# Expert rows of a mixture-of-experts layer: TensorE transposes replaced by permuted rows in DRAM, four loads and one VectorE block transpose

## The chip, the cores and the metric

The kernel runs on one core of one Trainium2 chip. The metric is the device time of one execution in microseconds. Three runs of the kernel before gave 649.6 us as their median (649.25 to 651.03).

## What is computed

Two residual layers over x (4 x 512 tokens, 512 channels, float32), in this order:

```
y  = bidirectional decaying scan over time (numerator / denominator), gated by a sigmoid of x
x  = x + moe(y)            # shared SwiGLU network + the one expert (of 8) that the router picks per token
y1 = the same scan with other weights, gated by the new x
x  = x + w2 . gelu(w1 . y1)   # activations and weights quantized (8-bit rows, ternary weights)
```

In the expert part each token's row y, times the router's score, goes through silu(y @ gate[e]) * (y @ up[e]) and then @ down[e], with 512 x 512 matrices. Everything is float32 up to the second network.

## The kernel before

**Stages.** The scans run over 32 chunks (128 channels x 512 time steps): chunks 0 to 15 for layer 0, chunks 16 to 31 for layer 1. A loop over z = 0 to 20 runs chunks 0 to 18 beside the router and the shared network (16 tiles); at its end tokens are scattered by expert into the DRAM tensor slot_rows, 23 slots of 128 rows (NS = 23). A second loop over s = 0 to 22, called rounds here, runs one expert slot per round and, in rounds 0 to 12, one of the chunks 19 to 31. After it comes the second network, 16 tiles.

**A round on TensorE (PE)**, in order (L1134 to L1147): the gate product of slot s+1 (e_gate, 4 matmuls of 128x512 float32, each as two instructions, L1085), the transposes of one quotient chunk (r_tr; two chunks in rounds 2 and 3, none after round 13), the transposes of slot s's hidden rows (e_h), the transposes of slot s+2's input rows (e_in), the up product of slot s+1 (e_up, L1085), the down product of slot s (e_down, L1127). All transposes are recorded at L971; four of them make one call.

**A round on VectorE (DVE)** (L1372 to L1383): scans of chunk n = s + 19 (two forward L1230 and L1233, one 2-column instruction L1236, two backward L1239 and L1241), the addition that completes the denominator (L1247), gate_t of slot s+1 (L1277), reciprocal (L1251), hidden of slot s+1 (L1294), quotient (L1270). For chunks 0 to 15 the addition of the denominator is on GpSimd (L580), for 16 to 31 on DVE (L1247).

**A round on ScalarE (ACT)** (L867 to L890): o_copy and store of slot s-1 (L775, L777), the exponentials of chunk n+1, gate_tanh (L725), r_out (L784), he_copy (L768), xe_copy of slot s+2 (L759: PSUM to xeT), xe_load of slot s+4 (L753: a DMA issued by ACT), source of chunk n+1 (L706), and weight rounding (ternary).

**A round on GpSimd (POOL)** (L652 to L668): sources of chunk n+1 (L568, waits for ACT's source), numerator of chunk n (L585), the load of a chunk, bonus of chunk n+1 (L574), guards of chunk n+2 (L560, L561), an indirect DMA that adds x, and loads of weights of the second network (two a round up to round 6).

SyncE (SP) issues the expert weights, 3 matrices of 1 MB per expert, when the buffers are read out. Each engine's order is written out by hand; only semaphores tie them.

**Around the change.** In step z = 19 ACT issues xe_load(0) and xe_load(1), copies two tiles of the shared network out of PSUM (L742), then waits for e_in(0) and e_in(1) with xe_copy(0) and xe_copy(1), issues xe_load(2) and xe_load(3), and only then comes to the exponentials and the source of chunk 18. On PE the tail of the shared network is interleaved:

```
down(NT - 4, NT - 3)
pe.wait_ge(s_sq, 1)
e_in(0)
down(NT - 2)
e_in(1)
down(NT - 1)
```

Of the kernel before, what the change touches and what calls it, by code (L numbers as in the profile page):

```python
# [10 lines left out]
ACT = mybir.ActivationFunctionType  # L11
AX = mybir.AxisListType

P = 128
# [29 lines left out]
def build(nc, x, xt, ft, cond, pvec, router, shared_w, expert_w, w1t, w2t, out, slot_rows, slot_out):  # L44
    B, KC, _, T = xt.shape
    C = KC * P
# [7 lines left out]
    NT = B * TQ  # L54
# [11 lines left out]
    x_rows = x.rearrange("b t c -> (b t) c")  # L66
    out_v = out.rearrange("b (q p) c -> (b q) p c", p=P)
    rows_v = slot_rows.rearrange("(s p) c -> s p c", p=P)
    moe_v = slot_out.rearrange("(s p) c -> s p c", p=P)
    f_v = ft.rearrange("b k p t -> (b k) p t")  # L70
    xt_v = xt.rearrange("b k p t -> (b k) p t")
# [36 lines left out]
    with ExitStack() as ctx:  # L108
# [3 lines left out]
        def sem(name):  # L112
            return ctx.enter_context(nc.semaphore(name))
# [140 lines left out]
        s_rms = sem("s_rms")  # L254
        s_wl = [sem("s_wl0"), sem("s_wl1"), sem("s_wl2")]
        s_xe = [sem("s_xe0"), sem("s_xe1")]
        s_xetr = sem("s_xetr")
        s_xeT = sem("s_xeT")
        s_ehtr = sem("s_ehtr")
        s_ehT = sem("s_ehT")  # L260
# [258 lines left out]
        def _(pool):  # L519
# [132 lines left out]
            for s in range(NS):  # L652
                n = chunk_at(STEPS_A + s)
                if n is not None:
                    if n + 1 < 2 * NCH:
                        sources(n + 1)
                    numerator(n)
                    if n + 3 < 2 * NCH:
                        k_load(n + 3)
                    if n + 1 < 2 * NCH:  # L660
                        bonus(n + 1)
                    if n + 2 < 2 * NCH:
                        guards(n + 2)
                if s < NCH - 2:
                    for m in [s] if s < NCH - 4 else [2 * s - 12, 2 * s - 11]:
                        add_x(m)
                for u in units_of(s + 1):
                    unit_load(u)  # L668
# [22 lines left out]
        def _(act):  # L691
# [52 lines left out]
            def ytok_copy(t):  # L744
                act.wait_ge(s_ytr, t + 1)
                act.wait_ge(s_score, t // 4 + 1)
                a_(ytok[:, t * C:(t + 1) * C], YPS[:, :], ACT.Copy, scale=score[:, t:t + 1]
                   ).then_inc(s_ytok, 1)

            def xe_load(s):  # L750
                if s >= 2:
                    act.wait_ge(s_xetr, s - 1)
                act.dma_start(xe[:, s % 2], rows_v[s]).then_inc(s_xe[s % 2], 16)  # L753

            def xe_copy(s):
                act.wait_ge(s_xetr, s + 1)
                if s >= 2:
                    act.wait_ge(s_u, NT + s - 1)
                a_(xeT[:, s % 2].rearrange("p k t -> p (k t)"), XPS[:, :], ACT.Copy).then_inc(s_xeT, 1)  # L759

            def he_copy(s):
                act.wait_ge(s_ehtr, s + 1)
# [49 lines left out]
            for z in range(STEPS_A):  # L812
                n, k = chunk_at(z), z - FIRST
                nxt = n + 1 if n is not None and n != NCH - 1 else NCH if z == NCH else None
                c = k % 4
                done = k // 4 * 4
                if z == NCH + 3:
                    act.wait_ge(s_scat, 16 * NT)
                    act.wait_ge(s_stat, NU)
                    xe_load(0)  # L820
                    xe_load(1)
                    down_copy(NT - 4)
                    down_copy(NT - 3)
                    xe_copy(0)
                    xe_copy(1)
                    xe_load(2)
                    xe_load(3)
                if 4 <= k < NT and c == 0:
                    down_copy(k - 2)
                if c in (1, 2) and 0 <= k < NT:  # L830
                    gate_tanh(k)
                if k == NT - 2:
                    gate_tanh(k + 1)
                if nxt is not None:
                    exps(nxt)
                    source(nxt)
                if 3 <= k < NT - 1 and c == 3:
                    down_copy(done)
                    down_copy(done + 1)
                if 4 <= k < NT - 4 and c == 0:  # L840
                    down_copy(k - 1)
                for i in squares_in(z) if z < NCH else ():
                    squares(i)
                if 0 <= k < NT and c == 0:
                    logit_copy(k // 4)
                    if k == NT - 4:
                        down_copy(k - 1)
                    gate_tanh(k)
                if z + 1 < NCH:
                    gates(z + 1)  # L850
                if 0 <= k < NT and c == 0:
                    scores(k // 4)
                for t in ytok_tiles(k) if 0 <= k < NT and c < 3 else ():
                    ytok_copy(t)
                if 0 <= k < NT - 4 and c == 2:
                    gate_tanh(k + 1)
                    for t in ytok_tiles(k + 1):
                        ytok_copy(t)
                if z == NCH + FIRST:
                    down_copy(NT - 2)  # L860
                    down_copy(NT - 1)
                if z == NCH + 2:
                    act.wait_ge(s_sq, 1)
                    a_(wq[:, :, 1:2], wq[:, :, 0:1], ACT.Sqrt).then_inc(s_sq, 1)
            gate_tanh(NT)

            for s in range(NS):  # L867
                n = chunk_at(STEPS_A + s)
                if s == NS - 1:
                    he_copy(s)  # L870
                if s:
                    o_copy(s - 1)
                if n is not None and n + 1 < 2 * NCH:
                    exps(n + 1)
                if s + 1 < NS:
                    gate_tanh(NT + s + 1)
                for j in ratios_of(s)[0:1]:
                    r_out(j)
                if s < NS - 1:
                    he_copy(s)  # L880
                if s + 2 < NS:
                    xe_copy(s + 2)
                for j in ratios_of(s)[1:]:
                    r_out(j)
                if s + 4 < NS:
                    xe_load(s + 4)
                if n is not None and n + 1 < 2 * NCH:
                    source(n + 1)
                for u in units_of(s):
                    ternary(u)  # L890
# [72 lines left out]
        def _(pe):  # L963
# [16 lines left out]
                    pe.wait_ge(s_rev, j)  # L980
                four(YPS, lambda q: yslot[:, j % 8, q * P:(q + 1) * P], ident[:], s_rtr)

            def e_in(s):
                pe.wait_ge(s_xe[s % 2], 16 * (s // 2 + 1))
                if s >= 1:
                    pe.wait_ge(s_xeT, s)
                else:
                    pe.wait_ge(s_pos, 1)
                four(XPS, lambda q: xe[:, s % 2, q * P:(q + 1) * P], ident[:], s_xetr)

            def down(*tiles):

                for m in tiles:
# [80 lines left out]
                    else:  # L1074
                        down(4 * b + 2)
            down(NT - 4, NT - 3)
            pe.wait_ge(s_sq, 1)
            e_in(0)
            down(NT - 2)
            e_in(1)  # L1080
            down(NT - 1)

            def e_product(m_, ps, done, at, s):
                for k in range(KC):
# [49 lines left out]
            for s in range(NS):  # L1134
                if s + 1 < NS:
                    e_gate(s + 1)
                for j in ratios_of(s)[0:1]:
                    r_tr(j)
                if s < NS - 1:
                    e_h(s)  # L1140
                if s + 2 < NS:
                    e_in(s + 2)
                for j in ratios_of(s)[1:]:
                    r_tr(j)
                if s + 1 < NS:
                    e_up(s + 1)
                e_down(s)  # L1147
# [66 lines left out]
        def _(dve):  # L1214
# [6 lines left out]
            def scans(n):  # L1221
# [15 lines left out]
                if n >= 1:  # L1237
# [2 lines left out]
                                      ALU.mult, ALU.add).then_inc(s_hd, 1)  # L1240
                v_.tensor_tensor_scan(both[:, 1, ::-1], d.to_broadcast([P, W]), fwd[:, 1, ::-1], 0.0,  # L1241
                                      ALU.mult, ALU.add).then_inc(s_hn, 1)
                if n < NCH:
                    return
                dve.wait_ge(s_exp, n + 1)
                dve.wait_ge(s_hd, n + 1)
# [33 lines left out]
            def hidden(k):  # L1280
                b, c, s = k // 4, k % 4, k - NT
                dve.wait_ge(s_gt, k + 1)
                dve.wait_ge(s_u, k + 1)
                if s < 0:
                    dst = shT[:, b % 2, c, :]
                    if b >= 2:
                        dve.wait_ge(s_down, 4 * (b - 1))
                else:
                    dst = hE[s % 2]
                    if s >= 2:  # L1290
                        dve.wait_ge(s_ehtr, s - 1)
                    else:
                        dve.wait_ge(s_zero, 16 * (NS + 1 + E - 1))
                v_.scalar_tensor_tensor(out=dst, in0=gt1, scalar=0.5, in1=UPS[k % 2 if s < 0 else 0][:, :],  # L1294
                                        op0=ALU.mult, op1=ALU.mult).then_inc(s_h, 1)

            def logits(b):
                t = slice(4 * b, 4 * b + 4)
# [30 lines left out]
            for z in range(STEPS_A):  # L1329
# [22 lines left out]
                if ks[1:]:  # L1352
                    gate_t(ks[1])
                    hidden(ks[1])
                if n is not None and z >= NCH:
                    quotient(n)
                if z == NCH + 1:
# [13 lines left out]

            for s in range(NS):  # L1372
                n = chunk_at(STEPS_A + s)
                if n is not None:
                    scans(n)
                if s + 1 < NS:
# [147 lines left out]
```

## Time and profile before

| | |
|---|---|
| median of three runs | 649.6 us |
| the profiled execution | 650.89 us |
| its span | 649.2 us |
| mean granted TensorE clock | 0.984 |
| busy PE / DVE / ACT / POOL | 570.5 / 471.0 / 344.4 / 337.1 us |

A "busy" engine executes an instruction that the trace records; the span is from the first to the last of them. The profiled execution took 650.89 us, 1.69 us more than its span. The rounds of the expert loop lie between about 245 us and 518 us of the span.

### The profile page before, as it was taken

How to read it: one execution, taken by the hardware profiler on the slowest of the kernel's cores; microseconds unless marked ns; L12 is line 12 of the kernel's file. 1: busy time of each engine (PE TensorE's matmuls, PEld its weight loads, DVE VectorE, ACT ScalarE, POOL GpSimd, SP SyncE). 2: the span in 40 equal slices, each digit the busy share in tenths (PEclk: the TensorE clock that was granted, in tenths of full speed). 3: DMA queues.
4: the chain of work that ended last, by engine and by line, in shares of the span. 5: the costliest groups of instructions: out<-in, count | busy, mean ns of one | idle time of the engine just before them, and what ended most of it. 6: DMA issues, size and time to landing. Idle time of an engine off the chain costs nothing.

```text
span 649.2 us, 7197 instructions
## 1 busy us (share of the span) xinstructions
PE 570.5 (88%) x1843; PEld 268.7 (41%) x1854; DVE 471.0 (73%) x604; ACT 344.4 (53%) x565; POOL 337.1 (52%) x330
## 2 busy tenths in 40 slices
PE   0008999999999978999999999999999877999996
PEld 0004444445445433444544545544444332444443
DVE  4897997997966666999998999401111078999983
ACT  5254745646532223656657523246551369899872
POOL 5886674865753735777767674601104843433200
PEclk9999999999999979899999999999999969999999
DMA  6546466364402732366667974976413954766753
GB/s 231 175 139 237 162 206 215 113 225 149 130 16 76 253 125 97 111 203 190 187 167 239 290 227 143 326 274 206 131 48 58 172 103 81 121 147 122 152 116 114
DMA packets 75734, 105.15 MB, mean 162 GB/s; under 512 B 43504, under 2 KB 43632, under 8 KB 72240
## 3 DMA queue, kind: packets, MB, share of 16 engines
q1 hardware_dynamic: 59440, 67.98, 34.4%
q0 software_dynamic: 9488, 24.39, 15.7%
q10 hardware_dynamic: 6768, 12.32, 5.5%
q8 instruction: 18, 0.29, 0.2%
q14 instruction: 20, 0.16, 0.1%
HBM read 72.43 MB, written 22.54 MB: 146 GB/s over the span
## 4 chain that ended last, share of the span: by engine, by line
PE 62%; DVE 11%; issue 10%; POOL 9%; ACT 4%; DMA 3%; POOLq 0%; ACTq 0%; DVEq 0%
PE bank L1085 20%; PE bank L1127 11%; PE bank L1197 7%; PE bank L1163 7%; PE bank L971 4%; PE bank L1065 4%; PE bank L1000 4%; DVE both L1251 3%; PE bank L1048 3%; POOL both L580 2%; DVE fwd L1230 2%; POOL both L585 2%; DVE fwd L1233 2%; POOL slot_rows L619 2%; DMA wexp<-in_expert_w_dram 1%
## 5 line engine op out<-in xcount | busy, mean ns | idle before, releaser
L1085 PE MATMUL bank<-wexp,work 128*128 x368 | 167.2, 598 | 2.8 <-issue 1.9
L1251 DVE RECIPROCAL both<-both 128x512 f32<-128x512 f32 x32 | 107.1, 3348 | 7.9 <-POOL both L580 7.9
L1085 PEld LDWEIGHTS bank<-wexp,work 128*128 128x128 f32 x368 | 68.8, 192 | 82.3 <-issue 82.3
L568 POOL TENSOR_TENSOR src<-src,kT 128x512 f32<-128x512 f32 x32 | 40.6, 1269 | 96.5 <-ACT src L706 87.5
L1127 PE MATMUL bank<-wexp,work 128*128 x184 | 82.7, 592 | 0.0
L1277 DVE SCALAR_TENSOR_TENSOR work<-work,bank 128x512 f32<-128x512 f32 x39 | 26.6, 681 | 75.0 <-ACT work L725 74.9
L1163 PE MATMUL bank<-region,wexp 128*128 128x512 bf16 x250 | 60.5, 391 | 5.5 <-ACT wexp L906 3.9
L1048 PE MATMUL bank<-region,wexp 128*128 128x512 f32 x128 | 59.6, 609 | 0.0
L1197 PE MATMUL bank<-region,wexp 128*128 128x512 bf16 x251 | 57.3, 379 | 1.8 <-DVE wexp L1432 1.6
L1065 PE MATMUL bank<-region,wexp 128*128 128x512 f32 x128 | 57.6, 592 | 0.0
L725 ACT ACTIVATE work<-bank 128x512 f32<-128x512 f32 x39 | 23.2, 594 | 64.6 <-PE bank L1085 37.2
L1127 PEld LDWEIGHTS bank<-wexp,work 128*128 128x128 f32 x184 | 34.9, 190 | 43.5 <-issue 43.5
L697 ACT ACTIVATE ex<-ex 128x512 f32<-128x512 f32 x32 | 20.1, 629 | 56.7 <-POOL ex L560 53.1
L1015 PE MATMUL bank<-region,rw 128*32 128x512 f32 x32 | 5.1, 718 | 50.6 <-DVE region L1270 50.5
L1000 PE MATMUL bank<-wexp,region 128*128 128x512 f32 x96 | 45.7, 625 | 0.0
L585 POOL TENSOR_TENSOR both<-both,kT 128x512 f32<-128x512 f32 x32 | 42.4, 1326 | 6.3 <-DVE both L1241 6.3
L912 ACT ACTIVATE wexp<-wexp,magic,sc 128x1024 f32<-128x1024 f32 x32 | 39.4, 1235 | 11.2 <-DVE sc L1417 11.2
L775 ACT ACTIVATE work<-bank 128x512 f32<-128x512 f32 x23 | 13.7, 595 | 59.6 <-PE bank L1127 59.6
L906 ACT ACTIVATE wexp<-bank,rsc 128x512 f32<-128x512 f32 x64 | 42.1, 677 | 4.7 <-PE bank L1163 4.7
L685 POOL TENSOR_TENSOR wexp<-wexp,ytok 128x512 f32<-128x512 f32 x12 | 15.2, 1270 | 52.2 <-ACT wexp L900 52.2
L1408 DVE TENSOR_REDUCE sc<-wexp 128x1 f32<-128x1024 f32 x32 | 38.8, 1212 | 4.8 <-ACT wexp L906 4.8
L674 POOL DMA_INDIRECT resid<-slot_out,pos x16 | 25.5, 1595 | 31.3 <-SPq L476 26.7
(160 smaller groups left out, 1019.3 us busy)
## 6 DMA issues: line engine op xcount, KB each, us to landing
wexp<-in_expert_w_dram SPq DMA_DIRECT2D x24, 1024.0 KB, 7.1
slot_rows<-work SPq DMA_DIRECT2D x24, 256.0 KB, 3.8
work<-slot_rows ACTq DMA_DIRECT2D x23, 256.0 KB, 4.0
slot_out<-work ACTq DMA_DIRECT2D x23, 256.0 KB, 4.6
kT<-in_ft_dram SPq DMA_DIRECT2D x19, 256.0 KB, 2.6
tx<-in_xt_dram SPq DMA_DIRECT2D x16, 256.0 KB, 3.0
work<-in_w1t_dram SPq DMA_DIRECT2D x16, 256.0 KB, 3.2
work<-in_w2t_dram SPq DMA_DIRECT2D x16, 256.0 KB, 3.8
```

The costliest lines, as they stand in the source:

```text
L568: g.tensor_tensor(out=src[:, 1], in0=src[:, 0], in1=kT[:, n % 3], op=ALU.mult).then_inc(s_pre, 1)
L585: g.tensor_tensor(out=h_num, in0=h_num, in1=kT[:, n % 3], op=ALU.add).then_inc(s_num, 1)
L906: a_(gel[:, t % 2, j * 512:(j + 1) * 512], HPS[j][:, :], ACT.Gelu, scale=rsc1[:, t:t + 1]).then_inc(s_gelu, 1)
L912: a_(gel[:, a, h * 1024:(h + 1) * 1024], gel[:, a, h * 1024:(h + 1) * 1024], ACT.Identity, scale=sc[:, a, 6:7], bias=magic[:, 0:1]).then_i ...
L1000: mm(down_bank(m)[:, :], shT[:, m // 4 % 2, j, m % 4 * P:(m % 4 + 1) * P], wsh[:, 2, j, :], start=j == 0, stop=False)
L1048: last = mm(GPS[k % 2][:, :], wsh[:, 0, j, c * P:(c + 1) * P], yb[:, j, :], start=j == 0, stop=j == KC - 1)
L1065: last = mm(UPS[k % 2][:, :], wsh[:, 1, j, c * P:(c + 1) * P], yb[:, j, :], start=j == 0, stop=j == KC - 1)
L1085: last = mm(ps[:, :], xeT[:, s % 2, k, :], wexp[:, bass.ds(at + (m_ * KC + k) * F, F)], start=k == 0, stop=k == KC - 1)
L1127: last = mm((DPS if s < NS - 1 else YPS)[:, :], left[:, j, :], wexp[:, bass.ds(at + (2 * KC + j) * F, F)], start=j == 0, stop=j == KF - 1)
L1163: last = mm(HPS[j][:, :], q1T[:, t % 2, k, :], w1T[:, k, j * 512:(j + 1) * 512], start=k == 0, stop=k == KC - 1)
L1197: last = mm(OPS[t % 2][:, :], q2T[:, t % 2, g, :], w2T[:, g, :], start=g == 0, stop=g == KG - 1)
L1251: v_.reciprocal(h_den, h_den).then_inc(s_rec, 1)
```

## The change

The rows are written to slot_rows with their channels permuted (within a row, position i*128 + k*32 + r holds channel k*128 + i*32 + r). Each slot is loaded by four DMAs, one per 32 partitions, each with runs of 128 floats. A VectorE transpose of 32x32 blocks then gives xeT directly, in SBUF. e_in on PE and xe_copy on ACT are gone. The denominators of chunks 20 to 31 are added on GpSimd; DVE keeps those of chunks 16 to 19. xe_load(2) and xe_load(3) move from step z = 19 to step z = 20.

```diff
+    parts_v = slot_rows.rearrange("(s j r) (i q) -> s i r j q", j=4, r=32, i=4)
@@ GpSimd, round s
                     if n + 1 < 2 * NCH:
                         sources(n + 1)
+                    if n >= NCH + 4:
+                        denominator(n)
                     numerator(n)
@@ ScalarE
-                a_(ytok[:, t * C:(t + 1) * C], YPS[:, :], ACT.Copy, scale=score[:, t:t + 1]
+                a_(ytok[:, t * C:(t + 1) * C].rearrange("p (i k r) -> p k i r", i=4, k=KC),
+                   YPS[:, :].rearrange("p (k i r) -> p k i r", k=KC, i=4), ACT.Copy, scale=score[:, t:t + 1]
                    ).then_inc(s_ytok, 1)
 
             def xe_load(s):
                 if s >= 2:
-                    act.wait_ge(s_xetr, s - 1)
-                act.dma_start(xe[:, s % 2], rows_v[s]).then_inc(s_xe[s % 2], 16)
-
-            def xe_copy(s):
-                act.wait_ge(s_xetr, s + 1)
-                if s >= 2:
-                    act.wait_ge(s_u, NT + s - 1)
-                a_(xeT[:, s % 2].rearrange("p k t -> p (k t)"), XPS[:, :], ACT.Copy).then_inc(s_xeT, 1)
+                    act.wait_ge(s_xeT, s - 1)
+                for i in range(4):
+                    act.dma_start(xe[32 * i:32 * i + 32, s % 2].rearrange("p (j q) -> p j q", j=4), parts_v[s, i]
+                                  ).then_inc(s_xe[s % 2], 16)
@@ ScalarE, step z = 19
-                    xe_copy(0)
-                    xe_copy(1)
-                    xe_load(2)
-                    xe_load(3)
@@ ScalarE, step z = 20
                 if z == NCH + FIRST:
+                    xe_load(2)
+                    xe_load(3)
                     down_copy(NT - 2)
                     down_copy(NT - 1)
@@ ScalarE, round s
                     he_copy(s)
-                if s + 2 < NS:
-                    xe_copy(s + 2)
@@ TensorE, before the rounds
             down(NT - 4, NT - 3)
-            pe.wait_ge(s_sq, 1)
-            e_in(0)
-            down(NT - 2)
-            e_in(1)
-            down(NT - 1)
+            down(NT - 2, NT - 1)
@@ TensorE, round s
                     e_h(s)
-                if s + 2 < NS:
-                    e_in(s + 2)
@@ VectorE, end of the scans of a chunk (before the denominator's addition)
-                if n < NCH:
+                if not NCH <= n < NCH + 4:
                     return
@@ VectorE
+            def rows_turned(s):
+
+                dve.wait_ge(s_xe[s % 2], 64 * (s // 2 + 1))
+                if s >= 2:
+                    dve.wait_ge(s_u, NT + s - 1)
+                v_.transpose(xeT[:, s % 2].rearrange("p k (j r) -> p j k r", j=4),
+                             xe[:, s % 2].rearrange("p (j k r) -> p j k r", j=4, k=KC)).then_inc(s_xeT, 1)
@@ VectorE, step z = 19, between the reciprocal and the quotient
+                if k == NT - 1:
+                    rows_turned(0)
+                    rows_turned(1)
@@ VectorE, first in round s
+                if s + 2 < NS:
+                    rows_turned(s + 2)
```

## Rows read from the trace of the kernel before

**Rows 1.** Stretches: start:end, length, busy of each engine, PE clock, DMA share, GB/s

```profile
350.00:400.00 50.00, 50.00 (x153) 24.82 (x152) 49.42 (x43) 22.44 (x38) 33.36 (x30) 1.00 0.70 221
400.00:450.00 50.00, 50.00 (x148) 24.36 (x147) 15.17 (x17) 18.97 (x31) 15.21 (x16) 1.00 0.80 254
...
234.00:240.00 6.00, 6.00 (x11) 2.90 (x12) 5.45 (x4) 0.60 (x1) 0.00 (x0) 0.50 0.00 1
```

**Rows 2.** Chain of waits, in order of time: start, us, what; rounds 2 to 16

```profile
288.07 3.71 PE bank L1085 x8
301.52 3.69 PE bank L1085 x8
...
371.45 3.44 PE bank L1085 x8
381.75 1.31 PE bank L971 x12
383.06 3.44 PE bank L1085 x8
...
440.25 3.44 PE bank L1085 x8
451.43 3.44 PE bank L1085 x8
```

**Rows 3.** Timeline of one round: start, us, engine, line, out<-in, [idle before <-releaser]

```profile
370.67 0.68 ACT L784 ACTIVATE ytok<-bank,osh 128x512 f32<-128x512 f32 x1
371.24 0.60 ACT L768 ACTIVATE work<-bank 128x512 f32<-128x512 f32 x1
371.50 0.33 ACTq L753 DMA_DIRECT2D work<-slot_rows  x1
371.50 0.67 DVE L1247 TENSOR_TENSOR both<-both,ex 128x512 f32<-128x512 f32 x1
371.72 0.61 ACT L759 ACTIVATE work<-bank 128x512 f32<-128x512 f32 x1
372.19 0.74 ACT L706 ACTIVATE src<-ex,cee 128x512 f32<-128x512 f32 x1
372.68 3.35 DVE L1251 RECIPROCAL both<-both 128x512 f32<-128x512 f32 x1
373.02 1.26 POOL L568 TENSOR_TENSOR src<-src,kT 128x512 f32<-128x512 f32 x1 [3.26 <-ACT src L706]
374.25 1.27 POOL L585 TENSOR_TENSOR both<-both,kT 128x512 f32<-128x512 f32 x1
...
376.43 1.27 POOL L574 TENSOR_TENSOR kT<-ex,kT 128x512 f32<-128x512 f32 x1
376.49 1.77 DVE L1270 SCALAR_TENSOR_TENSOR region<-both 128x512 f32<-128x512 f32 x1
```

**Rows 4.** Timeline of the passage from the shared network to round 0

```profile
230.14 0.81 ACTq L753 DMA_DIRECT2D work<-slot_rows  x2
...
233.98 1.08 PE L971 MATMUL bank<-ident,work 128*128 128x128 f32 x4 [3.61 <-issue]
...
241.50 0.60 ACT L759 ACTIVATE work<-bank 128x512 f32<-128x512 f32 x1 [5.80 <-PE bank L971]
...
245.58 1.26 POOL L568 TENSOR_TENSOR src<-src,kT 128x512 f32<-128x512 f32 x1 [12.46 <-ACT src L706]
...
248.15 0.69 DVE L1270 SCALAR_TENSOR_TENSOR region<-both 128x512 f32<-128x512 f32 x1 [8.67 <-POOL both L585]
...
251.92 1.22 DVE L1230 TENSOR_TENSOR_SCAN fwd<-bank,src 128x512 f32<-128x512 f32 x1
...
258.86 1.09 PE L971 MATMUL bank<-ident,work 128*128 128x128 f32 x8 [3.20 <-DVE work L1294]
...
260.51 5.37 PE L1085 MATMUL bank<-wexp,work 128*128 x8 [0.56 <-issue]
...
262.75 1.21 DVE L1230 TENSOR_TENSOR_SCAN fwd<-bank,src 128x512 f32<-128x512 f32 x1
```

More of the change, by code:

```diff
@@ L256, in build @@
         s_xe = [sem("s_xe0"), sem("s_xe1")]
-        s_xetr = sem("s_xetr")
         s_xeT = sem("s_xeT")
@@ L981, in r_tr @@
                 four(YPS, lambda q: yslot[:, j % 8, q * P:(q + 1) * P], ident[:], s_rtr)
[L983 to L989, printed above, removed]
             def down(*tiles):
```

## The prediction, written before the changed kernel ran

> **What bounds the kernel now.** I read the busy time by stretches first. Between 350 and 400 us PE is busy 50.00 of 50 us and DVE 49.42; between 400 and 450 us, where the chunks are done, PE alone is full and DVE has 15.17 us of work [rows 1]. So in the rounds a change is worth what it takes from PE, as long as DVE keeps up, and DVE has nearly nothing to spare in rounds 0 to 12. The chain of waits says the same: from round 4 on it consists of PE pieces alone. Its period, from one up product to the next, is 383.06 - 371.45 = 11.61 us with a chunk and 451.43 - 440.25 = 11.18 us without [rows 2]. Twelve transposes take 1.31 us, 0.109 us each; two products of eight instructions and the down product, at 3.44 us each, make the rest. Between the up products at 288.07 and 301.52 it is 13.45 us: rounds 2 and 3 have two calls of r_tr, with a wait for ACT's copy between [rows 2].
>
> DVE's own cycle, where PE does not hold it, is 262.75 - 251.92 = 10.83 us [rows 4].
>
> The second place is the passage into round 0, read in the timeline. PE sits 3.61 us until the first slot's rows have landed, then works at the lower level, 1.2 GHz: the stretch 234 to 240 us has a granted clock of 0.50 [rows 1, 4]. Meanwhile ACT waits 5.80 us for e_in(1), which stands behind down(14) on PE, and the source of chunk 18 stands behind that copy. So POOL idles 12.46 us, and DVE 8.67 us before its quotient [rows 4]. Then DVE's lateness comes back: PE waits 3.20 us for hidden(0), and its next product takes 5.37 us in place of 3.44, at a low clock again [rows 4].
>
> **The parts, in a round.** (a) e_in goes: 4 x 0.109 = 0.44 us of PE per round. (b) xe_copy goes from ACT: 372.19 - 371.72 = 0.47 us from start to start [rows 3]. (c) Three more DMA issues on ACT: two in a row took 0.81 us, so 0.41 each; four take 1.64 where one stood [rows 3, 4]. Behind them wait ACT's source(n+1), and POOL's sources(n+1). With the copy gone, the source starts at 371.24 + 0.1 + 1.64 = 373.0 in the frame of that round, 0.8 us later than now. The loads themselves are issued two rounds ahead of their use; with four transfers of 64 KB in place of one of 256 KB a landing of even twice the present 4 us is hidden. (d) The transpose on DVE. No row shows one. The nearest are one-pass instructions on the same 128x512 floats: 0.67 us (addition, L1247), and above them 1.22 (a scan) and 3.35 (the reciprocal) [rows 3, 4]. It only moves elements once, so I take 0.65 us, nearest to the addition, and keep 0.3 and 3.35 as ends. It stands first in DVE's round, where xeT is needed a whole round later, so only DVE's throughput pays. (e) The denominator leaves DVE, -0.6 us, and costs POOL 1.27 us (as L585). DVE's cycle is thus 10.83 - 0.6 + 0.65 = 10.9 us, under PE's new 11.17. POOL's round has an idle of 3.26 us in it [rows 3] and takes 1.27 more.
>
> The Trainium skill, in its page Vector Engine (DVE) Microarchitecture Reference (section The reshape front-end and per-opcode configuration), says that the 32x32 transpose sustains one element per cycle and lane; at the 0.96 GHz that the Trainium skill gives in VectorE: DVE Perf Modes (section Specifications), that is an estimate of 0.53 us plus a fixed part, and the sum by it would be the one below.
>
> (f) The wait that is new. POOL does sources(n+1) ahead of denominator(n), and sources(n+1) waits for ACT's source. So the reciprocal, which now starts at 372.68, must wait: source 373.0, sources 373.8 to 375.1 (1.23 between the starts of L568 and L585), denominator to 376.35 [rows 3]. That is 3.7 us later. It closes a loop: quotient(s-1), r_tr(s), e_h(s), he_copy(s), four issues, source, sources, denominator, reciprocal 3.35, hidden 0.6, quotient 0.6. From he_copy at 371.24 it comes to a quotient done at 380.9; the transposes after the next gate product started at 381.75, so these at 381.75 - 11.61 = 370.14, and the next r_tr is due 11.17 us later, at 381.3 [rows 2]. So the loop just fits, with 0.4 us to spare, and PE still sets the pace. What can push it over: the quotient at present takes 1.77 us, from 376.49 to 378.26, beside POOL's bonus that ends at 377.70 [rows 3]. It looks held until POOL's instruction is over. The SBUF — State Buffer page of the Trainium skill (section Who interferes with whom) says so: a DVE instruction with two SBUF inputs is blocked by a GpSimd instruction that reads SBUF, and one with a single input is not. By that rule the transpose runs free and the trace agrees on the quotient. After the change POOL's guards (two single-input instructions) lie where the quotient comes, so I add a mean of 0.2 us. Nine rounds (4 to 12) at 11.35: 9 x (11.61 - 11.35) = **-2.3 us** (bounds: -4.0 if the loop fits, 0 at 11.6).
>
> Rounds 13 to 20, eight without chunks: 8 x 0.44 = **-3.5 us**. Nothing there competes; this term holds unless something off PE ends last, and the chain has only PE there [rows 2].
>
> **The parts, in the passage.** ACT issues eight DMAs from 230.14, to 233.4, then two copies of 0.6 to 234.6. PE's down(14) waits for the first of them, so PE idles as long as now and starts at about 234.0, at the low clock again; 16 instructions take until 243.9, and the gate product starts there, 0.8 us earlier than now. The large effect is on the chunk: with both xe_copies gone the source of chunk 18 needs, after the copies, the 245.58 - 241.50 - 0.6 = 3.5 us that it needs now; POOL starts at 238.1 instead of 245.58. DVE's reciprocal ended at 248.15 - 8.67 = 239.5; two transposes to 240.8; the quotient to 241.5; then the 251.92 - 248.84 = 3.1 us of small work that lie before the scan now, and the scan of chunk 18 starts at 244.6, 7.3 us earlier [rows 4]. In step z = 20 ACT pays eight more issues: source(19) behind the first scan to 246.6, issues to 249.9, copies and tanh to 251.6, gate_t and hidden(0) to 253.0, where it now releases PE at 258.86, so -5.8. The next DVE round starts at 262.75 - 5.8 + 0.65 = 257.6, so -5.15. PE comes to e_h(0) at 243.9 + 24 x 0.43 + 0.44 = 254.6, no longer waits for hidden(0), and has no low clock in the next product: it would be 7 us ahead there. But hidden(1) comes out of DVE's round, only 5.15 us ahead, and PE waits for it some 1.5 us. With e_in gone from that round PE is ahead by 5.15 + 0.44 = **-5.5 us**. In rounds 2 and 3 (13.45 us) PE waits for ACT between its two calls of r_tr, and e_in lies beside that wait: **0**.
>
> The permuted write of ytok: ACT has a strided write in r_out, 0.68 us against 0.60 for the plain copy [rows 3]; 16 x 0.08 on ACT, with slack: **0** (bound +1.3 on the path).
>
> Sum: -5.5 - 2.3 - 3.5 = -11.3. The profiled execution took 650.9 us, so its successor 639.6; it was 1.3 us above the median of the runs, which so comes to **638.3 us**.
>
> **The rivals.** *B: the new loop sets the pace.* If the issues take more than 0.41 us each, or the quotient is held each round, the nine rounds take 11.6 to 12.2 us. At 12.1 they cost +4.4 where I have -2.3: 645. For it: DVE at 49.42 of 50, and only 0.4 us to spare. Against: the DVE sum of 10.9. *C: the early gain does not arise.* The four transfers land late (HBM reads of 512 B runs at the very moment the rows were scattered), or rows_turned, standing ahead of the quotient, waits for them. Each us that they land after 239.5 delays the passage; with -1 in place of -5.5, 642.8. Against: 230.14 to 233.98 is 3.8 us now, and there are 6 us of cover from the last issue. *D, slower than before: the transpose costs like the reciprocal.* At 3.35 us DVE's round is 13.6 us; rounds 4 to 12 cost 9 x (13.6 - 11.61) = +17.9, and the two turns in the passage take 2 x 2.7 = 5.4 from its gain; with -5.5 + 5.4 - 3.5 + 17.9 that is +14.3: 664. It decides from a transpose of about 2.1 us on, where 9 x (10.25 + 2.1 - 11.61) = 6.7 and 2 x 1.45 = 2.9 in the passage use up the 5.5 and 3.5. For it: nothing shows its price. Against: the reciprocal is an iterated operation, and moves nothing. *E:* PE gains all its time, loop fits: -5.5 - 4.0 - 3.5 - 1 = 635.6.
>
> The Trainium skill's page SBUF — State Buffer also says (Summary: rules for kernel authors) to move a DMA-bound transfer by one DMA over 128 partitions, not several; no row here has a slot loaded in parts. By that rule rival C gains weight, the terms being the same.
>
> **Chances.** Forecast and E together 0.63 (635 to 641), B 0.17 (641 to 647), C 0.11 (641 to 644), D 0.06 (over 650), something else with no gain 0.03. The range 634.0 to 645.5 holds about 0.8 to 0.85. A change under 0.3% (1.9 us) can't be told from none. Faster 0.88, same 0.04, slower 0.08.
>
> **What would show it.** The transpose's row on DVE near 0.65 us and unblocked; no L971 for xe, chain of PE pieces with a period of 10.74 us after 410 us; in rounds 4 to 12 a period between 11.2 and 11.6; reciprocal released by POOL's denominator, right behind sources; ACT's four issues in 1.6 us; the first scan of chunk 18 near 244.6, PE's idle before e_h(0) gone and a smaller one before e_h(1). I am wrong if DVE's round is over 11.6 us, or the scan of chunk 18 comes later than 248 us.

## The result: 0.46% faster, where 1.7% were forecast

The changed kernel takes 646.93 us (median of 17 runs, 645.78 to 648.36); the kernel before took 649.87 us in as many runs beside it. The ratio is 0.9954, with a 95% interval of 0.9942 to 0.9967: 3 us gained where 11.3 were forecast, and outside the stated range. The profiled execution took 646.32 us, its span is 644.6 us, 4.6 less than before. The rest of this section reads those 4.6 us.

First the stretches of the changed kernel (start:end, length, busy of PE, PE's weight loads, DVE, ACT, POOL, granted PE clock, DMA share, GB/s), which answer to [rows 1]:

```profile
350.00:400.00 50.00, 47.99 (x136) 22.71 (x135) 45.20 (x41) 20.34 (x33) 37.66 (x35) 1.00 0.68 208
400.00:450.00 50.00, 49.04 (x136) 23.08 (x135) 19.35 (x24) 17.75 (x28) 15.50 (x17) 1.00 0.88 272
```

PE was full there; now it idles 2 us of 50, and DVE, which was to be the tight one, idles too. Something that is neither engine's work has come in. The chain of waits of the changed kernel (start, us, what), up products of rounds 8 to 15, answers to [rows 2]:

```profile
356.80 3.69 PE bank L1068 x8
...
368.23 3.44 PE bank L1068 x8
...
378.53 0.87 PE bank L966 x8
379.41 1.06 issue
380.47 3.69 PE bank L1068 x8
...
391.90 3.44 PE bank L1068 x8
...
403.08 0.96 issue
404.04 3.70 PE bank L1068 x8
...
415.47 3.44 PE bank L1068 x8
...
426.21 3.43 PE bank L1068 x8
...
436.95 3.44 PE bank L1068 x8
```

(L1068 is a gate or an up product, L966 a transpose.) Periods alternate: 11.43, 12.24, 11.43, 12.14, 11.43, and from 426.21 on they are 10.74, as forecast. The eight transposes are the right ones, 0.87 us; what is new is a piece of 1 us called "issue", time in which PE waits for nothing that the profile shows, ahead of every other up product. The same two rounds in the timeline, with [idle before <-releaser], answer to [rows 3]:

```profile
368.46 0.60 ACT L767 ACTIVATE work<-bank 128x512 f32<-128x512 f32 x1
368.62 1.51 ACTq L757 DMA_DIRECT2D work<-slot_rows  x3
370.23 0.72 ACT L708 ACTIVATE src<-ex,cee 128x512 f32<-128x512 f32 x1 [1.17 <-issue]
371.04 1.27 POOL L568 TENSOR_TENSOR src<-src,kT 128x512 f32<-128x512 f32 x1 [2.89 <-ACT src L708]
372.26 1.26 POOL L580 TENSOR_TENSOR both<-both,ex 128x512 f32<-128x512 f32 x1
373.56 3.35 DVE L1232 RECIPROCAL both<-both 128x512 f32<-128x512 f32 x1 [1.75 <-POOL both L580]
377.38 0.81 DVE L1251 SCALAR_TENSOR_TENSOR region<-both 128x512 f32<-128x512 f32 x1
378.37 0.60 PE L966 MATMUL bank<-ident,region 128*128 128x128 f32 x4
378.81 0.60 PE L966 MATMUL bank<-ident,work 128*128 128x128 f32 x4
380.47 3.69 PE L1068 MATMUL bank<-wexp,work 128*128 x8 [1.06 <-issue]
...
388.67 0.68 DVE L1251 SCALAR_TENSOR_TENSOR region<-both 128x512 f32<-128x512 f32 x1
390.87 0.60 PE L966 MATMUL bank<-ident,region 128*128 128x128 f32 x4
391.30 0.60 PE L966 MATMUL bank<-ident,work 128*128 128x128 f32 x4
```

The quotient ends at 378.19 and its transposes start at 378.37: just in time, PE's array loses nothing there. But PE's sequencer, the part of PE that steps through its instruction list, stood at that wait. My reading, which e1 tests, is that what it has to do next, two register reads from SBUF for the up product (its place in wexp and its weights' count), began only then. The product starts 2.1 us after the transposes' start, where the two calls of transposes cover 0.87. One round later the quotient ends at 389.35, 1.5 us ahead of its transposes, and there is no gap: the gap delayed PE by about 1 us, so the next quotient is early again. Hence the alternation. The gaps follow the leads in all of rounds 5 to 13: the five quotients that ended 0.05 to 0.40 us ahead of their transposes were followed by a gap of 0.40 to 1.06 us before the up product (the one of 0.54 us, at 344.28, the profile puts down to the DMA of expert weights), the four that ended 0.97 us or more ahead by none.

The second place is the passage, answering to [rows 4]:

```profile
229.59 3.77 ACTq L757 DMA_DIRECT2D work<-slot_rows  x8
...
234.15 7.61 PE L987 MATMUL bank<-wexp,region 128*128 128x512 f32 x12 [4.50 <-ACT resid L744]
...
237.74 1.27 POOL L568 TENSOR_TENSOR src<-src,kT 128x512 f32<-128x512 f32 x1 [5.32 <-ACT src L708]
238.70 1.24 DVE L1283 STREAM_TRANSPOSE work<-work 128x512 f32<-128x512 f32 x2
...
243.32 10.46 PE L1068 MATMUL bank<-wexp,work 128*128 x24
...
243.87 1.21 DVE L1211 TENSOR_TENSOR_SCAN fwd<-bank,src 128x512 f32<-128x512 f32 x1
...
266.95 0.66 PE L966 MATMUL bank<-ident,work 128*128 128x128 f32 x4 [1.56 <-DVE work L1275]
268.46 5.39 PE L1068 MATMUL bank<-wexp,work 128*128 x8 [0.85 <-issue]
```

POOL's idle of 12.46 us is 5.32, the scan of chunk 18 starts at 243.87 (forecast 244.6), PE's idle before e_h(0) is gone, and the smaller one before e_h(1) is 1.56 us. Then comes what I had not: 0.85 us of "issue" behind it, and a product that takes 5.39 us instead of 3.44, at a granted clock of 0.68 (268.4 to 273.7 us).

### The profile page after: what moved, and what is told of

Read it like the earlier page. It is cut to its first block, busy times and chain, and to the rows that moved or that the text cites. A ratio compares the mean times of both kernels' runs of the same rounds, so it can differ in the third digit from the quotient of the medians.

```text
span 644.6 us, 7059 instructions
## 1 busy us (share of the span) xinstructions
PE 561.0 (87%) x1751; PEld 257.6 (40%) x1762; DVE 471.6 (73%) x615; ACT 335.1 (52%) x542; POOL 351.2 (54%) x342
## 4 chain that ended last, share of the span: by engine, by line
PE 64%; DVE 11%; issue 10%; POOL 8%; ACT 4%; DMA 2%; ACTq 1%; POOLq 0%; DVEq 0%
PE bank L1068 22%; PE bank L1110 11%; PE bank L1178 8%; PE bank L1144 7%; PE bank L1052 4%; PE bank L987 4%; DVE both L1232 3%; PE bank L1035 3%; PE bank L966 3%; POOL both L580 2%; DVE fwd L1211 2%; POOL slot_rows L619 2%; DVE fwd L1214 1%; POOL src L568 1%; DMA wexp<-in_expert_w_dram 1%
## 5 line engine op out<-in xcount | busy, mean ns | idle before, releaser
L1068 PE MATMUL bank<-wexp,work 128*128 x368 | 167.6, 599 | 7.3 <-issue 6.8
L1068 PEld LDWEIGHTS bank<-wexp,work 128*128 128x128 f32 x368 | 68.7, 192 | 87.8 <-issue 87.8
L727 ACT ACTIVATE work<-bank 128x512 f32<-128x512 f32 x39 | 23.1, 593 | 57.9 <-PE bank L1068 31.3
L580 POOL TENSOR_TENSOR both<-both,ex 128x512 f32<-128x512 f32 x28 | 35.4, 1265 | 11.2 <-DVE both L1220 11.2
L574 POOL TENSOR_TENSOR kT<-ex,kT 128x512 f32<-128x512 f32 x32 | 40.7, 1271 | 0.6
```

What stands on the lines that cost most here:

```text
L580: g.tensor_tensor(out=h_den, in0=h_den, in1=ex[:, n % 2, 1], op=ALU.add).then_inc(s_den, 1)
L1068: last = mm(ps[:, :], xeT[:, s % 2, k, :], wexp[:, bass.ds(at + (m_ * KC + k) * F, F)], start=k == 0, stop=k == KC - 1)
```

## The experiments

All ratios are to the kernel before, run on the same chip, with 95% intervals. The changed kernel itself stands at 0.9954.

**e1: the register reads made early.** Theory 1 against theory 2, as the expectation states them.

```diff
+            def e_up_ready(s):
+                return e_weights(s), pe.value_load(tabi[0:1, 0, s:s + 1], min_val=16, max_val=16 * E)
-            def e_up(s):
-                at = e_weights(s)
-                e_loaded(s, 1)
+            def e_up(s, ready):
+                at, loaded = ready
+                pe.wait_ge(s_wl[1], loaded)
                 pe.wait_ge(s_h, NT + s)
@@ round s
                     e_gate(s + 1)
+                    ready = e_up_ready(s + 1)
                 for j in ratios_of(s)[0:1]:
                     r_tr(j)
```

> The changed kernel, with the two register reads that e_up(s+1) needs (its address in wexp and its weights' count) made on PE's sequencer right after the gate product, ahead of the waits of r_tr and e_h; nothing else differs. Theory 1 (register reads laid bare): the 6.8 us of idle that the changed kernel shows in 7 gaps of 0.8 to 1.6 us before an up product are the reads from SBUF that PE's sequencer can only begin once the late quotient has let r_tr go; moved ahead they are covered by the gate product. Gaps before the up products under 1.5 us in sum, mean period of rounds 7 to 12 from 11.8 down to 11.2 to 11.4 us, time about 642 to 643 us, ratio to the kernel before 0.988 to 0.990. Theory 2 (the loop quotient - r_tr - e_h - four issues - sources - denominator - reciprocal is itself 11.8 us long): the idle moves in front of r_tr and the period stays 11.8, time 646 to 647, ratio 0.995.

Measured: 641.9 us, ratio 0.9874 (0.9851 to 0.9897). The only edit is where two reads stand, and the 6.8 us of "issue" in front of gate and up products are gone from PE's list of waits. Lines of its timeline, from rounds 1, 2, 3, 7 and 10:

```profile
266.58 0.66 PE L966 MATMUL bank<-ident,work 128*128 128x128 f32 x4 [2.11 <-DVE work L1279]
267.07 3.60 PE L1068 MATMUL bank<-wexp,work 128*128 x8
...
280.93 0.63 PE L966 MATMUL bank<-ident,region 128*128 128x128 f32 x4 [2.52 <-ACT ytok L783]
281.39 3.60 PE L1068 MATMUL bank<-wexp,work 128*128 x8
...
295.33 5.30 PE L1068 MATMUL bank<-wexp,work 128*128 x8
...
346.00 0.59 ACT L767 ACTIVATE work<-bank 128x512 f32<-128x512 f32 x1
...
346.80 3.70 PE L1113 MATMUL bank<-wexp,work 128*128 x8 [1.47 <-issue]
...
376.87 0.60 PE L966 MATMUL bank<-ident,region 128*128 128x128 f32 x4
377.30 0.60 PE L966 MATMUL bank<-ident,work 128*128 128x128 f32 x4
377.74 3.60 PE L1068 MATMUL bank<-wexp,work 128*128 x8
```

Between transposes and product nothing is left, and from round 8 on all periods with a chunk are 11.17 or 11.18 us. Nor do the quotients come earlier: in rounds 5 to 7 and 9 to 12 they end 0.16 to 0.32 us ahead of their transposes, as those with a gap did in the changed kernel, and no gap follows. Theory 1 holds, theory 2 falls: the loop through ACT, POOL and DVE is not longer than PE's own round.

Not all of the 6.8 us is won. PE's waits for ACT's r_out in rounds 2 and 3 grow from 1.0 to 4.7 us, and the product behind the second of them, a pause of 2.13 us, takes 5.30 us. Round 7 takes 13.66 us. The 1.47 us of "issue" in it, ahead of the down product, are not register reads by these rows: ACT's he_copy, which that product needs, ends at 346.59, 0.2 us before it, and ACT had waited 5.8 us for weights of the second network. With that round the mean of the nine periods from 308.20 us on is 11.45 us.

The product behind e_h(1) runs at full rate, after an idle of 2.11 us. In the changed kernel it was 1.56 us and then 0.85 of "issue", and the product was slow. e2 (1.96 and then 0.85 us) has it slow too, e7 and e10 (2.10 and 2.12 us, reads early) at full rate. That the added 0.85 us brought the low clock fits these runs but is not shown apart from the rest.

**e2: the transposes alone**, all late denominators back on DVE.

```diff
-                    if n >= NCH + 4:
-                        denominator(n)
-                if not NCH <= n < NCH + 4:
+                if n < NCH:
                     return
```

> The changed kernel with all denominators of chunks 16 to 31 on DVE, as before the change: the transposes alone. If the late reciprocal (3.6, 1.8 us of idle on DVE until POOL's denominator) is what makes the quotient late and PE wait, then without it DVE's round is 10.83 + 0.65 = 11.5 us, no row of reciprocal waits for POOL, and rounds 4 to 12 take 11.5 us where they take 11.8: 2 to 3 us faster than the changed kernel, ratio to the kernel before 0.990 to 0.992. If the reciprocal's wait is harmless, DVE's load of 11.5 us makes it the same or slower than the changed kernel: ratio 0.995 to 0.998.

Measured: 641.68 us, ratio 0.9881 (0.9847 to 0.9915). No reciprocal waits for POOL in the rounds; of the nine periods from round 4 on, the first five are 11.17 to 11.18 us and the others 11.44 to 11.79, a mean of 11.36. So without POOL's part of the change it is 5 us faster than with it, where 2 to 3 were expected. DVE's larger load bites late, when its lead is used up: the quotient ends 5.3 us ahead of its transposes in round 4, and 0.4 in round 10.

**e3: the denominator ahead of sources(n+1) on POOL.**

```diff
-                    if n + 1 < 2 * NCH:
-                        sources(n + 1)
                     if n >= NCH + 4:
                         denominator(n)
+                    if n + 1 < 2 * NCH:
+                        sources(n + 1)
```

> The changed kernel with POOL's denominator(n) ahead of sources(n+1), so that it waits for DVE's scan and not for ACT's source. Theory 2 with theory 1 behind it: the loop through ACT's four issues is cut, the reciprocal waits 0.5 us at most, the quotient comes 1.5 to 2 us earlier, r_tr never stands, the gaps before the up products of rounds 4 to 12 go, period 11.2 us: time about 642 to 643, ratio 0.988 to 0.990. If something else is late (sources and so the next scans, 1.3 us later on POOL): period 11.6 or more, ratio 0.993 to 0.997.

Measured: 641.93 us, ratio 0.9892 (0.9852 to 0.9931).

**e4: ACT's source ahead of the load issues.**

```diff
-                if s + 4 < NS:
-                    xe_load(s + 4)
                 if n is not None and n + 1 < 2 * NCH:
                     source(n + 1)
+                if s + 4 < NS:
+                    xe_load(s + 4)
```

> The changed kernel with ACT's source(n+1) ahead of the four load issues of slot s+4. The four issues take 1.77 us between he_copy and source; behind the source they leave the loop, which becomes 1.7 us shorter. If the four issues are the term that closes the loop: reciprocal 1.7 us earlier, gaps of rounds 4 to 12 gone, period 11.2, ratio 0.988 to 0.990, as with the denominator first. If the place of the denominator alone matters, as in the changed kernel: ratio 0.995.

Measured: 642.23 us, ratio 0.9885 (0.9856 to 0.9913). In e3 the period is 11.17 to 11.18 us from round 4 on, in e4 also but for two: 12.95 us from round 7 to 8, where the quotient is 0.54 us late for PE and 0.79 of "issue" follow, and 11.27 behind it. The "issue" before gate and up products falls from 6.8 us to 3.4 in e3 and 4.0 in e4; but for those 0.79 it is left in rounds 1 to 3. From about 295 to 425 us DVE's waits name, of the changed kernel, of e3 and of e4 (waiter <- releaser: us in total, times, longest):

```profile
DVE both L1232 <- POOL both L580: 13.1, 9, 2.9
```

```profile
DVE both L1232 <- POOL both L580: 1.6, 2, 1.2
```

```profile
DVE both L1232 <- POOL both L580: 10.4, 8, 3.3
```

In e4 the reciprocal still waits 10.4 us, and outside that one period it costs nothing. Its wait is not the harm; how late the quotient comes is. In e4 it ends 1.2 to 1.6 us ahead of its transposes in rounds 5 to 7 and 9 to 12, and that is enough.

**e5: the register reads made early in the kernel before.** The edit of e1.

> The kernel before, with the two register reads of e_up(s+1) moved ahead of r_tr, as in e1. In the kernel before, rounds 4 to 12 already run at 11.61 us with no gap, so nothing is won there; its gaps before the up products (1.9 us in 3 pieces and one of 0.9) should go: about -2.5 us, ratio 0.996. If register reads explained the whole gain of e1 independent of the change, the ratio would be 0.992 like e1 against the changed kernel.

Measured: 647.73 us, ratio 0.9962 (0.9948 to 0.9977), -2.35 us: as expected. The same edit is worth 5 us to the changed kernel. So the change made them costly: it took e_in, which had helped to cover the reads, off PE, and made the quotient later.

**e6: POOL's part alone**, in the kernel before, one load issue on ACT.

```diff
                         sources(n + 1)
+                    if n >= NCH + 4:
+                        denominator(n)
                     numerator(n)
@@ VectorE
-                if n < NCH:
+                if not NCH <= n < NCH + 4:
                     return
```

> The kernel before, with only the denominators of chunks 20 to 31 moved to POOL behind sources(n+1), as in the change; transposes stay on PE, one load issue on ACT. The reciprocal then waits for he_copy + copy + one issue + source + sources + denominator; from he_copy at 371.24 the source starts at 372.19 as before, the denominator is done at 375.5 and the reciprocal is 2.9 us later than now, the quotient at about 380.0, 1.7 us ahead of the r_tr due at 381.75. If my loop account holds, rounds 4 to 12 stay at 11.6 and the time is within 0.3% of the kernel before (ratio 0.998 to 1.003). If the move of the denominator by itself costs, through DVE and POOL blocking each other: gaps as in the changed kernel, ratio 1.005 to 1.008.

Measured: 650.89 us, ratio 1.0009 (0.9991 to 1.0028): no difference, as the account of the loop said. DVE, in one round of it:

```profile
370.63 1.27 POOL L580 TENSOR_TENSOR both<-both,ex 128x512 f32<-128x512 f32 x1
371.93 3.35 DVE L1253 RECIPROCAL both<-both 128x512 f32<-128x512 f32 x1 [1.24 <-POOL both L580]
375.75 0.81 DVE L1272 SCALAR_TENSOR_TENSOR region<-both 128x512 f32<-128x512 f32 x1
377.97 0.60 PE L973 MATMUL bank<-ident,region 128*128 128x128 f32 x4
378.41 1.04 PE L973 MATMUL bank<-ident,work 128*128 128x128 f32 x8
```

The quotient ends at 376.56, 1.4 us ahead of its transposes (1.7 expected), and that margin keeps the sequencer ahead. So the move of the denominators is harmless alone and the transposes alone are good (e2); together they are 5 us slower than the transposes alone.

**e7: all three cures together** (e1, e3, e4).

> The changed kernel with all three cures: register reads ahead (e1), denominator ahead of sources (e3), source ahead of the load issues (e4). If each cure alone already brought rounds 4 to 12 to PE's own 11.17 us, together they add only what the register reads cost in rounds 1 to 3 (1.0 to 1.6 us each): 640 to 642 us, ratio 0.986 to 0.988. If there is more to gain in those rounds: below 0.984.

Measured: 638.91 us, ratio 0.9828 (0.9798 to 0.9857): 11.2 us less than the kernel before. It is somewhat better than expected. That it comes to the size of the forecast (11.3) does not speak for the forecast: three edits that it did not foresee were needed, and its sum had the nine rounds at 11.35 us where these take 11.2.

**e8: e7 with ACT's order in the passage changed.**

```diff
+                    down_copy(NT - 4)
+                    down_copy(NT - 3)
                     act.wait_ge(s_scat, 16 * NT)
                     act.wait_ge(s_stat, NU)
                     xe_load(0)
                     xe_load(1)
-                    down_copy(NT - 4)
-                    down_copy(NT - 3)
@@ step z = 20
-                    xe_load(2)
-                    xe_load(3)
@@ behind the steps
             gate_tanh(NT)
+            xe_load(2)
+            xe_load(3)
```

> e7 with ACT's order in the passage changed: the two copies out of PSUM (down 12, 13) ahead of the loads of slots 0 and 1, and gate_tanh(16) and the copies of down 14, 15 ahead of the loads of slots 2 and 3 (8 issues, 4.2 us). PE then does not idle 4.5 us before down(14) and does not work at the low clock after it, and hidden(0) no longer waits 1.6 us for the tanh. If PE in the passage is bound by hidden(1), which comes from DVE: -1.6 us against e7, ratio 0.984 to 0.986. If PE's own start decides: -3 to -4 us, ratio 0.981. If PE's longer idle before e_h(1) brings the low clock back: as e7.

Measured: 637.47 us, ratio 0.9805 (0.9781 to 0.9829), 1.4 us under e7, though the intervals overlap. PE's idle of 4.5 us ahead of down(14) is gone, but 2.87 us come in ahead of the gate product, which starts at 240.11, just behind the first of DVE's two transposes of rows (1.24 us for both, from 239.25); these stand behind a reciprocal. The three products from there on take 13.64 us in place of 10.46. The gain over e7 is that of the first of the three cases; the ratio lies nearer the second, as e7 itself was faster than expected.

**e9: ACT's order in rounds 2 and 3.**

```diff
+                two = len(ratios_of(s)) == 2
+                if two:
+                    gate_tanh(NT + s + 1)
+                    r_out(ratios_of(s)[0])
                 if n is not None and n + 1 < 2 * NCH:
                     exps(n + 1)
```

> e8 with ACT's order changed in rounds 2 and 3 alone: gate_tanh and the first r_out ahead of the exponentials of the next chunk. In e7 and e8 PE waits 3.1 us in round 2 for that r_out, which stands behind exponentials that wait for POOL's guards, and then works its next product at the low clock (5.30 and 4.69 us in place of 3.44). If that order is the cause: the wait shrinks to about 0.5 us, the product takes 3.5 us, 3 to 4 us faster than e8, ratio 0.975 to 0.977. If ACT is late there for the weight loads that it waits for ahead of both (4.5 us), or DVE is not ready for the next round: within 1 us of e8, 0.979 to 0.981.

Measured: 636.0 us, ratio 0.9774 (0.9747 to 0.9801). The wait in round 2, in e7 and then in e9:

```profile
281.50 0.63 PE L966 MATMUL bank<-ident,region 128*128 128x128 f32 x4 [3.12 <-ACT ytok L783]
281.96 5.30 PE L1068 MATMUL bank<-wexp,work 128*128 x8
```

```profile
279.75 0.63 PE L970 MATMUL bank<-ident,region 128*128 128x128 f32 x4 [2.17 <-ACT ytok L783]
280.22 5.29 PE L1072 MATMUL bank<-wexp,work 128*128 x8
```

Only 0.95 us of it went, against the 2.6 expected, and the slow product stayed. The ratio lies between the two cases that I had, and the gain over e8 is within the intervals. ACT waits there for weights of the second network ahead of both orders (4.53 us in e7, 5.3 in e9), which I had as the rival; no run takes that wait away.

**e10: e2 with the register reads early**: the change without POOL's part.

> The transposes alone (e2, all late denominators on DVE) with the register reads ahead (e1). It says what the move of the denominators to POOL is worth. By DVE's sum (10.83 + 0.65 = 11.5 us a round against PE's 11.17) PE must run into DVE by 0.3 us a round once DVE's lead of the first rounds is used up: mean period of rounds 4 to 12 of 11.3 us, 1 to 2 us slower than e7 (ratio 0.985 to 0.987). If DVE's lead lasts to round 12, or its true round is under 11.2 us: as e7, 0.982 to 0.984, and the move is not needed.

Measured: 637.96 us, ratio 0.9819 (0.98 to 0.9839), not slower than e7. The periods from round 4 to 12 that the chain shows are 11.17 or 11.18 but for one of 11.60 and one of 11.35. My expectation of 1 to 2 us lost was wrong: the quotients' lead shrinks to 0.06 to 0.4 us in rounds 9 to 13, and with the reads early that is still in time. The denominators need not have moved. Against e2 (0.9881) the early reads win 0.6% here, so they matter without POOL's part as well.

**e11: e9 with the denominators on DVE.**

> e9 with all late denominators back on DVE: the transposes, register reads ahead, source ahead of the load issues, ACT's orders in the passage and in rounds 2 and 3. e10 against e7 says that the denominators on POOL win nothing once the register reads are covered. If that holds here too: as e9 or 1 us better, ratio 0.975 to 0.978. If DVE, now ahead by less because PE starts the rounds earlier, becomes the bound: mean period of rounds 4 to 12 of 11.4 us, 2 us slower than e9, ratio 0.980 to 0.982.

Measured: 635.31 us (635.1 to 636.87), ratio 0.9774 (0.9761 to 0.9787). This is the fastest version: 2.3% under the kernel before, 1.8% under the changed one. It is as fast as e9, so here too the move to POOL wins nothing.

## Why the prediction was wrong, point by point

The span of 644.6 us against 649.2, cut at the same up products (start to start) and at the table load of ACT before the passage (226.85 before, 226.15 after):

| part | forecast | profile after |
|---|---|---|
| ahead of the passage | 0 | -0.7 |
| passage, to the up product at 288.07 (283.72 after) | -5.5 | -3.65 |
| round 3, to 301.52 (297.85) | 0 | +0.7 |
| rounds 4 to 12, to 406.29 (404.04) | -2.3 | +1.4 |
| rounds 13 to 20, to 496.13 (490.65) | -3.5 | -3.2 |
| the rest, with the second network | 0 | +0.9 |

**The step that failed** is in (f) of the prediction: "So the loop just fits, with 0.4 us to spare, and PE still sets the pace." The loop's times were good. From he_copy to the start of source it gave 1.74 us, measured 1.77 (368.46 to 370.23); to the start of the reciprocal 5.11, measured 5.10; to the end of the quotient 9.7, measured 9.7. The quotient was in time for the array, to 0.2 us. It was not in time for the sequencer, which has the next product's registers to read before it can start that product; the forecast put nothing for these reads. By the leads above, 0.97 us ahead was enough and 0.40 was not. The term was put at 11.35 us a round and came to 106.19 / 9 = 11.80, a miss of 4.0 us. Against PE's own 11.17 the nine rounds are 5.6 us longer: four "issue" gaps make 3.4 of it, the wait put down to expert weights 0.5, and small delays around these gaps the rest. e1 changes only the place of the reads and takes seven of the nine periods to 11.17 or 11.18 us; the others are 12.87, behind a slow product, and 13.66, where ACT is late. e2, e3 and e4 bring the quotient earlier instead and win as much in all. The nine rounds take 104.8 us in e1, 102.1 in e2, 100.7 in e3 and 102.6 in e4.

**The passage** missed 1.9 us: scan, transposes and the wait of e_h(1) came within 0.9 us of the forecast, but the product behind that wait took 5.39 us in place of 3.44, where I had counted on full rate. The register reads (0.85 us) lengthened the pause ahead of it. In e1 it is at full rate; that the reads caused the slow product is likely by that, and not shown apart.

Right in size: **the transpose on DVE**, 0.65 taken:

```profile
L1283 DVE STREAM_TRANSPOSE work<-work x23: 654/700/706, 238.7 to 484.0; 128x512 f32<-128x512 f32 x23
```

(min/median/max in ns.) That is 0.70 us, so rival D had no ground. The rule of the Trainium skill, page Vector Engine (DVE) Microarchitecture Reference, section The reshape front-end and per-opcode configuration, that the transpose sustains one element per cycle and lane gives an estimate of 0.53 us plus a fixed part, and the trace agrees if that part is 0.17 us. **The issues on ACT**, 0.41 each taken, are 0.47 (3.77 us for eight). **The rounds without chunks** gave 0.44 us each in seven of the eight, with 10.74 as period; round 13, which still turns a chunk's quotient on PE, took 11.43 for 11.61. **The loads** of 64 KB landed in 2.4 us in the median, and DVE's first two transposes started at 238.70, right behind the reciprocal, so rival C had no ground either. **DVE's sum** of 10.9 us: that it is under PE's 11.17 is borne out by e1, e3 and e4, where PE sets the pace in the late rounds.

Rival B came nearest: the rounds did take 11.8, and I put 0.17 on it. It was half right: the issues did cost a little more than 0.41 us, and a shorter loop (e3, e4) cures the rounds. But its mechanism was "the new loop sets the pace", and e1 leaves the whole loop as it is and still has periods of 11.17 us.

The second network took 0.9 us longer than before in the two profiles. Over the two kernels and the eleven experiments its time from the first product to the end lies between 124.1 and 126.5 us without order, also in kernels that gained all the rest, so I take it, as the 0.7 us ahead of the passage, for the scatter of single executions; nothing was run to settle it. The medians differ by 2.9 us, the profiled executions by 4.6.

## What to carry to other kernels

A wait that is met just in time for the array may be too late for the engine's sequencer: what it must do by itself behind the wait, here two register reads from SBUF, lies open then. Put such reads ahead of the last wait that can be late, and look in the profile for short "issue" pieces that appear where work was removed. Then check what ended just before each: in e1 one such piece ended with ACT's copy, and was no read. When a sum says that a loop fits with a few tenths to spare, ask what the removed work was covering, and take an edit (an order, a read) that gives back a microsecond before counting on the gain. Test each part of a change alone: the denominators' move had a good reason on paper and was worth nothing.

## What the runs showed of the hardware

- Two register reads by PE's sequencer, laid bare, delayed a product to 2.1 us behind the start of the transposes whose wait stood ahead of them (378.37 to 380.47). The Trainium skill, page DMA: Bandwidth & Descriptors, section Latency and other measured facts, puts the floor of a tensor load near 0.6 us. If the two reads are of that kind, two of them would be an estimate of 1.2 us; no run here measured one by itself.
- The next product starts 3.53 us behind one that follows such a gap (380.47 to 384.00), in place of 3.44 (391.74 to 395.18).
- Pauses of 2.11 and 2.52 us on PE were followed by products at full rate (e1), pauses of 2.13 (e1) and 2.17 us (e9) by slow ones of 5.30 and 5.29 us, each at a granted clock of 0.67. The pause's length alone did not decide it; what did stays open.
- A 32x32-block transpose of 128x512 float32 on VectorE takes 0.70 us (654 to 706 ns over 23), also where it lies beside a POOL instruction (378.11 to 378.81, POOL's L561 from 377.74 to 378.74).
